# First attention of a four-stage network: probabilities and values in fp32, one product where there were three

### Which function is being tuned?

```python
def _L0_xattn_ref(x, context, Wq, Wk, Wv, Wo, bo):
    ...
    q = (x @ Wq).reshape(b, n, h, d).transpose(0, 2, 1, 3)
    k = (context @ Wk).reshape(b, -1, h, d).transpose(0, 2, 1, 3)
    v = (context @ Wv).reshape(b, -1, h, d).transpose(0, 2, 1, 3)
    sim = jnp.einsum('bhid,bhjd->bhij', q, k) * scale
    attn = jax.nn.softmax(sim, axis=-1)
    out = jnp.einsum('bhij,bhjd->bhid', attn, v)
    out = out.transpose(0, 2, 1, 3).reshape(b, n, h * d)
    return out @ Wo + bo
...
x = x + _L0_xattn_ref(_layernorm(x, axis=-1), ctx_768, ...)
```

### What does the change do?

The values are kept once, in fp32. ScalarE copies the even banks of them and VectorE the odd ones. Only one exponential is taken, into fp32, in a ring of 4; GpSimd's subtraction goes. The product with the values is one fp32 matmul in place of three fp16 ones. The loops over the banks of values are unrolled, and the addition of the output bias to x moves from the GpSimd of block 0 to that of the attention block. The scores, the maxima and the projections stay as they are.

```diff
-        v_hi = arena_v[:, 0:NT * H0 * (DH0 + 1)].rearrange("p (t h d) -> p t h d", t=NT, h=H0)
-        v_lo = arena_v[:, NT * H0 * (DH0 + 1):].rearrange("p (t h d) -> p t h d", t=NT, h=H0)
+        v_all = arena_v[:, :].bitcast(F32).rearrange("p (t h d) -> p t h d", t=NT, h=H0)
...
-                def value_halves(k):
-                    for j in range(8):
-                        act.wait_ge(p0_mm, k * 8 + (NM + j + 1))
-                        nc.scalar.activation(v_hi[:, k * 4 + j // 2, HH * (j % 2):HH * (j % 2) + HH, 0:DH0],
-                                             banks[(NM + j) % 8][:, :].rearrange("p (h d) -> p h d", h=HH),
-                                             ACT.Copy).then_inc(p0_hi, 1)
...
+                for u in range(0, NV, 2):
+                    act.wait_ge(p0_mm, NM + u + 1)
+                    nc.scalar.activation(v_all[:, u // 2, 0:HH, 0:DH0],
+                                         banks[(NM + u) % 8][:, :].rearrange("p (h d) -> p h d", h=HH),
+                                         ACT.Copy).then_inc(v_act, 1)
...
+                for u in range(1, NV, 2):
+                    dve.wait_ge(p0_mm, NM + u + 1)
+                    nc.vector.tensor_copy(v_all[:, u // 2, HH:H0, 0:DH0],
+                                          banks[(NM + u) % 8][:, :].rearrange("p (h d) -> p h d", h=HH)).then_inc(v_dve, 1)
...
-        RING = 2
+        RING = 4
...
-        p32 = sb1("p32", [P, 2, 2 * QT * S])
-        p_hi = sb1("p_hi", [P, RING, 2 * QT * S], F16)
-        p_lo = sb1("p_lo", [P, RING, 2 * QT * S], F16)
+        p32 = sb1("p32", [P, RING, 2 * QT * S])
...
-                        pe.wait_ge(lo_ready, heads(b, s) + par + 1)
+                        pe.wait_ge(p32_ready, heads(b, s) + par + 1)
...
-                                nc.tensor.matmul(dst, p_hi[:, ring, at:at + P], v_hi[:, tile, h, :], start=(k == 0),
-                                                 stop=False)
-                                nc.tensor.matmul(dst[:, 0:DH0], p_hi[:, ring, at:at + P], v_lo[:, tile, h, :],
-                                                 start=False, stop=False)
-                                last = nc.tensor.matmul(dst, p_lo[:, ring, at:at + P], v_hi[:, tile, h, :], start=False,
+                                last = nc.tensor.matmul(o_bank[:, c0:c0 + DH0 + 1], p32[:, ring, at:at + P],
+                                                        v_all[:, s // HP * QT + k, h, :], start=(k == 0),
                                                         stop=(k == QT - 1))
...
-                    nc.scalar.activation(p_hi[:, s % RING, cols], score_bank[s % 2][:, cols], ACT.Exp, scale=SCALE0)
-                    wait(act, lo_ready, heads(b, s) + par - 3)
-                    nc.scalar.activation(p32[:, s % 2, cols], score_bank[s % 2][:, cols], ACT.Exp,
+                    nc.scalar.activation(p32[:, s % RING, cols], score_bank[s % 2][:, cols], ACT.Exp,
                                          scale=SCALE0).then_inc(p32_ready, 1)
...
-                            nc.gpsimd.tensor_tensor(p_lo[:, s % RING, cols], p32[:, s % 2, cols], p_hi[:, s % RING, cols],
-                                                    ALU.subtract).then_inc(lo_ready, 1)
```

More of the change, by code:

```diff
@@ L93, in cross_ffn_network @@
         wd_inv = sb("wd_inv", [D, 1])
-        arena_v = sb("arena_v", [P, NT * H0 * (2 * DH0 + 1)], F16)
+        arena_v = sb("arena_v", [P, 2 * NT * H0 * (DH0 + 1)], F16)
         arena_o = sb("arena_o", [P, NT * H0 * DH0])
-        v_hi = arena_v[:, 0:NT * H0 * (DH0 + 1)].rearrange("p (t h d) -> p t h d", t=NT, h=H0)
-        v_lo = arena_v[:, NT * H0 * (DH0 + 1):].rearrange("p (t h d) -> p t h d", t=NT, h=H0)
+        v_all = arena_v[:, :].bitcast(F32).rearrange("p (t h d) -> p t h d", t=NT, h=H0)
         o_all = arena_o[:, :].rearrange("p (t h d) -> p t h d", t=NT, h=H0)
@@ L122, in cross_ffn_network @@
             sem(n) for n in ("ctx_hi_ready", "ctx_lo_ready", "wv_hi_ready", "wv_lo_ready"))
-        p0_mm, p0_hi, p0_lo = sem("p0_mm"), sem("p0_hi"), sem("p0_lo")
+        p0_mm, p0_hi, p0_lo, v_act, v_dve = (sem(n) for n in ("p0_mm", "p0_hi", "p0_lo", "v_act", "v_dve"))
         NM = 4
@@ L150, in _ @@
                                         base=0, pattern=[[-1, P]], channel_multiplier=1).then_inc(fills, 1)
-                nc.gpsimd.memset(v_hi[:, :, :, DH0:DH0 + 1], 1.0).then_inc(fills, 1)
+                nc.gpsimd.memset(v_all[:, :, :, DH0:DH0 + 1], 1.0).then_inc(fills, 1)
                 nc.gpsimd.memset(minus_half[:, :], -0.5).then_inc(fills, 1)
@@ L163, in _ @@
                                         ALU.mult).then_inc(z0_ready, 1)
[L165 to L168, removed]
             @block.scalar
@@ L182, in _ @@
                                          ACT.Copy).then_inc(p0_hi, 1)
-                def value_halves(k):
-                    for j in range(8):
-                        act.wait_ge(p0_mm, k * 8 + (NM + j + 1))
-                        nc.scalar.activation(v_hi[:, k * 4 + j // 2, HH * (j % 2):HH * (j % 2) + HH, 0:DH0],
-                                             banks[(NM + j) % 8][:, :].rearrange("p (h d) -> p h d", h=HH),
-                                             ACT.Copy).then_inc(p0_hi, 1)
-                with act.Fori(0, NV // 8) as k:
-                    value_halves(k)
+                for u in range(0, NV, 2):
[3 more added lines that the diff above has]
+                                         ACT.Copy).then_inc(v_act, 1)
                 for n in range(NT // 4):
@@ L220, in _ @@
                                             ALU.subtract).then_inc(p0_lo, 1)
[L221 to L228, removed]
+                for u in range(1, NV, 2):
+                    dve.wait_ge(p0_mm, NM + u + 1)
+                    nc.vector.tensor_copy(v_all[:, u // 2, HH:H0, 0:DH0],
+                                          banks[(NM + u) % 8][:, :].rearrange("p (h d) -> p h d", h=HH)).then_inc(v_dve, 1)
                 for n in range(NT // 4):
-                    dve.wait_ge(p0_hi, Z_AT + n + 1)
+                    dve.wait_ge(p0_hi, NM + n + 1)
                     nc.vector.tensor_tensor(zt_lo[:, 512 * n:512 * n + 512], banks[(Z_AT + n) % 8][:, :],
@@ L247, in _, with bank_free @@
                 pe.wait_ge(wv_lo_ready, 1)
[L249 to L261, removed]
+                def bank_free(u):
+                    if u % 2 == 0:
+                        pe.wait_ge(v_act, u // 2 + 1)
+                    else:
+                        pe.wait_ge(v_dve, u // 2 + 1)
+                for u in range(NV):
+                    if u >= 8:
+                        bank_free(u - 8)
+                    elif u >= NM:
+                        pe.wait_ge(p0_lo, u - NM + 1)
+                    tokens = slice(P * (u // 2), P * (u // 2) + P)
+                    heads = slice(512 * (u % 2), 512 * (u % 2) + 512)
+                    bank = banks[(NM + u) % 8]
+                    nc.tensor.matmul(bank[:, :], ctx_hi[0:C, tokens], wv_hi[0:C, heads], start=True, stop=False)
+                    nc.tensor.matmul(bank[:, :], ctx_lo[0:C, tokens], wv_hi[0:C, heads], start=False, stop=False)
+                    nc.tensor.matmul(bank[:, :], ctx_hi[0:C, tokens], wv_lo[0:C, heads], start=False,
+                                     stop=True).then_inc(p0_mm, 1)
                 pe.wait_ge(z0_ready, 2)
                 for n in range(NT // 4):
-                    wait(pe, p0_lo, Z_AT + n - 7)
+                    bank_free(NV - 8 + n)
                     for j in range(4):
@@ L296, in cross_ffn_network @@
             sem(n) for n in ("qk_done", "qk_hi_ready", "qk_lo_ready", "max_done", "max_read", "shift_turned"))
-        rows_clear, scores_done, p32_ready, lo_ready, pv_done, sum_inverted, o_read = (
-            sem(n) for n in ("rows_clear", "scores_done", "p32_ready", "lo_ready", "pv_done", "sum_inverted", "o_read"))
+        rows_clear, scores_done, p32_ready, pv_done, sum_inverted, o_read = (
+            sem(n) for n in ("rows_clear", "scores_done", "p32_ready", "pv_done", "sum_inverted", "o_read"))
         shift_row = [sem("shift_row_even"), sem("shift_row_odd")]
@@ L378, in values @@
                             c0 = (DH0 + 1) * (2 * q + par)
-                            dst = o_bank[:, c0:c0 + DH0 + 1]
                             for k in range(QT):
-                                tile = b * QT + (s // HP * QT + k)
                                 at = QT * S * par + S * k + P * q
-                                nc.tensor.matmul(dst, p_hi[:, ring, at:at + P], v_hi[:, tile, h, :], start=(k == 0),
-                                                 stop=False)
-                                nc.tensor.matmul(dst[:, 0:DH0], p_hi[:, ring, at:at + P], v_lo[:, tile, h, :],
-                                                 start=False, stop=False)
-                                last = nc.tensor.matmul(dst, p_lo[:, ring, at:at + P], v_hi[:, tile, h, :], start=False,
```

(9 more changed lines are left out.)

### What does the profiler show before the change?

One profiled execution on the slowest core, in us unless ns is written; L12 is line 12 of the kernel. 1 busy time (PEld: TensorE's weight loads), 2 busy tenths in 40 slices (PEclk: granted clock), 3 DMA queues, 4 the chain that ended last, 5 costly groups with the idle time before them and its releaser, 6 DMA issues. The chain is left out here.

```text
span 613.1 us, 15672 instructions
## 1 busy us (share of the span) xinstructions
PE 522.1 (85%) x5603; PEld 327.0 (53%) x5604; DVE 477.5 (78%) x1175; ACT 405.1 (66%) x867; POOL 317.7 (52%) x414
## 2 busy tenths in 40 slices
PE   2887999999999987997767899999689999996344
PEld 2343788888888866887633455455323333333103
DVE  2996899999999952678747677777688999966696
ACT  3672999999999983566723455555337888884334
POOL 1630888888888885454103688888533111113002
PEclk9895999999999997999957999999758999997555
DMA  9000000000000003300004300000000000000001
GB/s 227 17 1 0 3 3 4 4 3 4 3 3 3 4 3 114 137 1 2 0 1 54 51 8 16 18 16 14 13 5 14 13 4 2 2 3 0 1 1 68
DMA packets 12256, 12.85 MB, mean 21 GB/s; under 512 B 4939, under 2 KB 10582, under 8 KB 11830
## 3 DMA queue, kind: packets, MB, share of 16 engines
q1 hardware_dynamic: 12182, 11.88, 7.9%
HBM read 7.55 MB, written 1.05 MB: 14 GB/s over the span
## 5 line engine op out<-in xcount | busy, mean ns | idle before, releaser
L445 POOL TENSOR_TENSOR p_lo<-p,p_hi 128x512 f16<-128x512 f32 x128 | 147.8, 1157 | 39.2 <-ACT p L417 34.5
L1367 DVE TENSOR_REDUCE neg_max<-wide 128x2 f32<-128x512 f32 x128 | 84.1, 684 | 5.3 <-PE wide L1271 3.4
L1347 ACT ACTIVATE arena_v<-wide 128x512 f32<-128x512 f32 x128 | 76.3, 599 | 15.6 <-PE wide L1289 12.4
L415 ACT ACTIVATE p_hi<-wide 128x512 f16<-128x512 f32 x128 | 76.4, 597 | 12.0 <-PE wide L364 8.1
L459 DVE TENSOR_REDUCE neg_max<-wide 128x4 f16<-128x1024 f32 x64 | 78.3, 1224 | 5.6 <-PE wide L342 1.3
L1102 ACT ACTIVATE arena_v<-wide 128x256 f32<-128x256 f32 x128 | 49.0, 383 | 49.6 <-PE wide L1067 35.7
L1204 POOL TENSOR_TENSOR mix<-mix,arena_v 128x256 f32<-128x256 f32 x96 | 69.9, 728 | 16.8 <-DVE arena_v L1160 5.4
L417 ACT ACTIVATE p<-wide 128x512 f32<-128x512 f32 x128 | 77.0, 602 | 0.0
L1160 DVE SCALAR_TENSOR_TENSOR arena_v<-arena_v,gate,wide 128x256 f32<-128x256 f32 x128 | 58.6, 478 | 23.1 <-ACT arena_v L1102 19.7
L383 PE MATMUL wide<-arena_v,p_hi 128*128 128x65 f16 x512 | 54.7, 195 | 4.3 <-POOL p_lo L445 4.0
L1065 PE MATMUL wide<-arena_v,zt_halves 128*128 128x512 f16 x128 | 50.0, 391 | 7.4 <-PEq L675 4.1
(11 more groups left out here) (271 smaller groups left out, 1343.7 us busy)
## 6 DMA issues: line engine op xcount, KB each, us to landing
shift_rows<-neg_max_t SPq DMA_DIRECT2D x128, 0.5 KB
arena_v<-in_f_w SPq DMA_DIRECT2D x1, 2048.0 KB, 8.0
arena_o<-ctx_halves SPq DMA_DIRECT2D x12, 128.0 KB
arena_v<-arena_o SPq DMA_DIRECT2D x96, 16.0 KB
xres<-in_x SPq DMA_DIRECT2D x1, 1024.0 KB, 8.8
out<-xres SPq DMA_DIRECT2D x4, 256.0 KB, 2.2
arena_o<-in_ctx_t SPq DMA_DIRECT2D x1, 768.0 KB, 5.8
arena_v<-in_ctx_tok SPq DMA_DIRECT2D x1, 768.0 KB, 4.5
```

Source lines behind the costliest of these rows:

```text
L415: nc.scalar.activation(p_hi[:, s % RING, cols], score_bank[s % 2][:, cols], ACT.Exp, scale=SCALE0)
L445: nc.gpsimd.tensor_tensor(p_lo[:, s % RING, cols], p32[:, s % 2, cols], p_hi[:, s % RING, cols], ALU.subtract).then_inc(lo_ready, 1)
L1347: nc.scalar.activation(p1[:, s % RING1, :], score_bank[s % 2][:, :], ACT.Exp, scale=SCALE1).then_inc(p1_ready, 1)
L1367: nc.vector.tensor_reduce(neg_max1[:, g, QT * j:QT * j + QT], max_bank[s % 2][:, :].rearrange("p (q k) -> p q k", q=QT), AX.X, ALU.max, ne ...
```

### How long did it take before?

| what | value |
|---|---|
| median of 3 runs | 614.59 us |
| the profiled execution: time, span | 615.05 us, 613.1 us |
| PE, PEld busy in the span | 85%, 53% |
| DVE, ACT, POOL busy in the span | 78%, 66%, 52% |
| 120 to 140 us, busy us of 20: PE, PEld, DVE, ACT, POOL | 20.00, 16.71, 18.40, 18.91, 17.27 |
| the same stretch, granted TensorE clock | 1.00 (full speed) |
| 228 to 232 us, busy us of 4: PE, PEld, DVE, ACT, POOL | 2.84, 2.10, 0.64, 3.64, 3.42 |
| L383, L385, L387 products with the values | 3 x 512, 195, 192 and 194 ns each |
| L383 weight load, fp16 128x128 | 512, mean 97 ns |
| L445 GpSimd subtraction | 128, mean 1157 ns |
| L415, L417 exponentials | 128 each, 597 and 602 ns |
| L187 and L225, the halves of the values | 31 and 29 in the first 40 us, 599 and 681 ns each |

### What did the forecast say?

TensorE was taken to bound the attention steps; 59 full steps at 0.94 us more give 55 us, with small terms for drain and block 0, so 614.6 + 55 = about 670 us, 8 times in 10 between 655 and 684 us.

### Faster or slower?

The kernel now needs 9.6% more time.

The changed kernel takes 673.71 us (median of 5 runs, 670.12 to 674.20) against 614.58 us (5 runs, 612.47 to 614.64): a ratio of 1.0957, with a 95% interval of 1.0934 to 1.0980. It is 59 us slower. The profiled execution took 670.12 us, with a span of 668.2 us.

A forecast was written before the change was run, and what follows sets the result against it.

The forecast's parts named there:

- TensorE bounds the attention steps, and the passes that go are not what ends one: Attention steps: TensorE is busy without a gap for 2.69 us a step; the removed ScalarE and GpSimd work does not end it.
- An fp32 product is two loads of 0.11 us, whatever moves: Products with the values: each fp32 matmul leaves two load records, 0.11 us apart, though only 65 columns move.
- The products grow by 0.94 us, the step from 2.69 to about 3.6 us: Full attention steps: eight fp32 products take 1.76 us in place of 0.82 us; some 59 steps add 55 us.
- The forecast of 1.76 us: Products with the values in one step: eight fp32 products take 16 x 0.11 = 1.76 us.
- The last five steps lose 0.3 us each and the drain gains 2 us as the last subtraction goes: End of attention: the last five steps, which also waited for GpSimd, lose perhaps 0.3 us each; the drain gains some 2 us.
- Block 0 moves by less than 1 us: Block 0: stays bound by its three matmuls per bank and moves by less than 1 us.
- The rival of the prediction: Products with the values: load hides behind the previous matmul, 0.055 us a record, near 613 us; faster by over 0.2%: 0.05.

### Why was the prediction right?

The main cause of the measured 59 us is the weight load of the fp32 product with the values. The eight fp32 products of a step are loaded in sixteen pieces of 128 columns, one every 0.111 us, and TensorE, busy for all of the 20 us from 120 on both before and after the change, takes 1.83 us for them where 24 fp16 products took 0.82 us. With half of the stationary columns the pieces came every 0.058 us and the kernel took 630.17 us in place of 673.71; with half of the moving columns a step took 3.67 us in place of 3.70 and the kernel 674.06 us. Fewer products, a third as many, were not cheaper ones.

Point by point:

- *TensorE bounds the attention steps, and the passes that go are not what ends one.* Right. With ScalarE's second exponential and GpSimd's subtraction taken out and the fp16 products kept, a step took 2.685 us against 2.707, and the kernel 607.71 us against 614.49.
- *An fp32 product is two loads of 0.11 us, whatever moves.* Right. It was read from the fp32 output projection, where 128 columns move; for 65 it measured 0.111 us. The inference that a shorter moving operand does not shorten the load rested on comparing a load of 128 columns with one of 32, 0.9 ns a column; the kernel with 64 stationary columns gave 0.86 ns a column. The Trainium skill, page "TensorE: Matmul & The Clock Gate", section "LDWEIGHTS (loading the stationary operand)", gives the time of a load in ns as its columns divided by 1.2, an estimate of 0.83 ns a column. By that rule the trace agrees, with 0.86 ns a column from 64 to 128 columns; the records of the loads are longer as a whole, 138 and 193 ns. The same page, section "Weight-path perf modes — Fast Weight Load (FWL) and DoubleRow", says that the fast load is on for 128 columns of a type other than fp32. The traces do not show that mode by itself, but they agree with what follows from it: with 128 stationary columns fp16 products followed one another every 0.034 us, and fp32 records every 0.111 us.
- *The products grow by 0.94 us, the step from 2.69 to about 3.6 us.* A little short: they grew by 1.01 us and the step to 3.70. The forecast of 1.76 us was sixteen distances of 0.11 us; from the first matmul of the products to the first of the scores 1.83 us passed, 0.05 us more than sixteen distances of 0.111 us. A full step grew by 0.99 us between the two traces (2.707 to 3.696), which is 56.3 us for 57 steps against the 55 us that were forecast for 59.
- *The last five steps lose 0.3 us each and the drain gains 2 us as the last subtraction goes.* This is the step that missed most. By these terms the last six outputs, one full step at 0.94 us and the last five, would have come 0.4 us later in all; they came 3.5 us later (18.36 against 14.85 us). The forecast let the waits for GpSimd take up most of the longer products. Removing the second exponential and the subtraction was worth 4.1 us there (10.74 us in the kernel with the removal alone), but the fp32 products then cost 7.6 us: six times 1.01 us, some 0.9 us because the granted clock fell to 0.60 during the last product, and 0.1 us each because 1.93 us and not 1.83 passed from their first matmul to the next scores when no projection stood ahead of them.
- *Block 0 moves by less than 1 us.* Right as far as it can be read. The last matmul of the values' projection began at 40.13 us before and at 40.14 us in the changed kernel with half of the moving columns, both with a granted clock of 0.83 from 20 to 30 us. In the profiled execution of the changed kernel, at 1.00, it began at 38.72 us. Its first output came 2.6 us sooner than before; whether the 1.2 us that this leaves, gained between 40 us and that output, are the clock's or the change's is open.

The time forecast, 670 us, lies 3.7 us under the median of 673.71, and both the full steps and the drain were put too low. That the profiled execution took 670.12 us is chance: it had the highest mean granted clock of the five, 0.913 against 0.904 to 0.906.

The rival of the prediction, that the load hides behind the matmul before it and the time ends near 613 us, fell with the first trace, and the runs say why: with 128 stationary fp32 columns the records came every 0.11 us, whether 65 or 33 columns moved, so it is the matmul that hides behind the load. That matmul cannot be priced by itself here, but the kernel with 64 stationary columns bounds it: a whole record, load and matmul of 65 columns, fitted into 0.058 us.

### What carries over to other kernels?

Count loads, not products: here, where the moving operand (65 columns) is narrower than the stationary one (128), an fp32 matmul cost what its weights took to load, twice over, and three fp16 matmuls with 128 stationary columns were cheaper (0.82 against 1.83 us for the same eight products). What such a product costs where the moving operand is the wider one, these runs do not show. Before work is taken from one engine and given to another, look at which engine is busy without a gap: a pass of ScalarE and all of GpSimd's attention work were worth 7 us of 614, and 1 us more per step on TensorE, over 64 steps, cost 66. A distance between records in another stage of the same kernel, with the stationary shape that is wanted, priced the new product better than the duration of one record would have: the records came every 0.111 us and lasted 0.193 us (load) and 0.273 us (matmul).

### What was not expected of the hardware?

- GpSimd's subtraction was off the path in the 57 full steps and on it in the drain, where TensorE has less to do per step: TensorE's waits for it were 3.7 us there and 0.3 us elsewhere, and the last six outputs came in 10.74 us without it and without the second exponential, against 14.85 us with both, where a gain of 2 us had been forecast.
- With 64 stationary columns the loads stood still before 59 of the 64 groups of products, 0.21 us each and 12.4 us in all, "issue" by the profile, which they did not with 128 (0.2 us in all, with 65 moving columns and with 33). A similar 0.21 us stands between the maxima, with 64 rows, and the projections, with 128 rows, in every kernel. That the change of tile shape is the cause is argued from where the gaps stand; no run tests it.
